# Attention of a four-layer transformer-like model in float32: output projection folded into the values, P times V tile by tile

### What does this kernel compute?

```
h = film(rmsnorm(x, norm1_w), cond, film1_w, film1_b)
Q = h @ q_w + q_b;  K = h @ k_w + k_b;  V = h @ v_w + v_b          # (2, 1024, 256)
attn = softmax(Q K^T / 16)                                         # (2, 1024, 1024)
x = x + (attn @ V) @ proj_w + proj_b
x = x + gelu(film(rmsnorm(x, norm2_w), ...) @ mlp_w1 + mlp_b1) @ mlp_w2 + mlp_b2
```

### Which lines change?

The weights of V are multiplied by those of the projection once, near the end of the first layer's MLP (stages wt and wv: six transpositions of 128x128 and six matmuls of 128x256), and v_b times proj_w is added to the row of proj_b. V then already holds projected values, so the stage pr has no matmul left. P times V gives tokens by features, tile by tile: eight matmuls of 128x256 with the turned probabilities as the stationary side, in a PA bank that VectorE empties, scaled by the reciprocal row sum, straight into x. The values are computed behind the first two score tiles, in PA banks (before: ahead of the scores, in PD banks). Tile t-2 is multiplied behind the turn of tile t; the multiplications of the last two tiles of a batch lie behind the turn of the next stage's tokens. The values and the probabilities before their turn lie at other places of R. Parts of ScalarE, of the numbering of the jobs, and the old functions that the listing above shows are left out here.

```diff
-SCHED += mlps(0, "m", {0: [None, ("ws", 1), ("yn", 1)]}, {NTILE - 1: [("h0", 0)]}) + [("h0", 1), ("lb", 0)]
-SCHED += [("n1", 0), ("qkv", 0), ("att", 0), ("ao", 0), ("n1", 1), ("qkv", 1), ("pr", 0), ("pn", 0), ("att", 1), ("ws", 2), ("ws", 3), ("ao", 1)]
-SCHED += mlps(1, "n2", {0: [None, ("pr", 1), ("pn", 1)], },
+SCHED += mlps(0, "m", {0: [None, ("ws", 1), ("yn", 1)]}, {NTILE - 1: [("h0", 0)], B * NTILE - 6: [("wt", 0)], B * NTILE - 4: [("wv", 0)]}) + [("h0", 1)]
+SCHED += [("n1", 0), ("qk", 0), ("lb", 0), ("att", 0), ("az", 0), ("n1", 1), ("ao", 0), ("qk", 1), ("pr", 0), ("pn", 0),
+          ("att", 1), ("ws", 2), ("az", 1)]
+SECOND = mlps(1, "n2", {0: [None, ("pr", 1), ("pn", 1)]},
               {NTILE: [("x2", 0)], NTILE + 1: [("a1", 0)], NTILE + 2: [("g", 0)], NTILE + 3: [("a2", 0)], NTILE + 4: [("f2", 0)],
                NTILE + 5: [("fn", 0)], NTILE + 7: [("n3", 0), ("qk3", 0), ("qk3", 1)],
                NTILE + 8: [("qk3", 2), ("qk3", 3)]})
+SCHED += SECOND[:1] + [("ws", 3), ("ao", 1)] + SECOND[1:]
...
+def attention(stage):
+
+    if stage == "att":
+        jobs = [("s", 0), ("s", 1)] + [("v", j) for j in range(TWO)]
+        for t in range(NT - 1):
+            jobs += [("t", t)] + [("s", t + 2)] * (t + 2 < NT) + [("o", t - 2)] * (t >= 2)
+        return jobs
+    return [("o", NT - 3), ("t", NT - 1)] if stage == "az" else [("o", NT - 2), ("o", NT - 1)]
...
-        by_dve = int(tag in ("qk3", "v3", "f2"))
+        by_dve = int(tag in ("wt", "wv", "v1", "o", "qk3", "v3", "f2"))
...
         QT = R[:, 8192:10240].rearrange("p (k t) -> p k t", k=KB)
         KT = R[:, 10240:12288].rearrange("p (k t) -> p k t", k=KB)
-        V = R[:, 12288:14336].rearrange("p (t d) -> p t d", t=NT)
+        V = R[:, 0:2048].rearrange("p (t d) -> p t d", t=NT)
+        PX = R[:, 4096:6144].rearrange("p (s n) -> p s n", s=2)
+        WVT = C2[:, 0:KB * D].rearrange("p (k n) -> p k n", k=KB)
+        VBC = S2[:, 0:KB * P].rearrange("p (k m) -> p k m", k=KB)
         PT = R[:, 16384:20480].rearrange("p (k q) -> p k q", k=NT)
-        OT = [flat(XN[:, b]).rearrange("p (k t) -> p k t", k=KB) for b in range(B)]
-
-        X2T = [OT[1], XT[:, 1]]
+        X2T = [flat(XN[:, 1]).rearrange("p (k t) -> p k t", k=KB), XT[:, 1]]
         GT = R[:, 14336:16384].rearrange("p (k t) -> p k t", k=KB)
         Y8 = R[:, 13824:13824 + 2 * QTOK].rearrange("p (s t) -> p s t", s=2)
...
             def att(b):
+                po.wait_ge(s_rowbias, 1)
                 for t in range(NT):
-                    po.wait_ge(s_max1, b * NT + t + 1)
+                    po.wait_ge(s_max1, b * NT + t // 2 + 1)
                     prebias(b, t, BC[:, BP, :])
 
...
+            def probs(b, t):
+                act.wait_ge(s_nmax, b * NT + t + 1)
+                act.activation(PX[:, t % 2, :], PDF[:, t % 2, :], ACT.Exp, bias=NMS[:, b, t:t + 1],
+                               scale=float(D) ** -0.5, accum_out=SM[:, b, t:t + 1]).then_inc(s_exp1, 1)
+
+            def probs_turned(b, t):
+                for s in range(2):
+                    act.activation(PT[:, 4 * s:4 * s + 4, (t % TPC) * P:(t % TPC + 1) * P],
+                                   bank(b, "p", t, s).rearrange("p (k q) -> p k q", k=4), ACT.Copy).then_inc(s_aev, 1)
+
+            def att(stage):
+                def f(b):
+                    for kind, t in attention(stage):
+                        if kind == "s":
+                            probs(b, t)
+                        elif kind == "t":
+                            probs_turned(b, t)
+                return f
 
...
+            def wt(b):
                 pe.wait_ge(s_wain, 32)
+                o = abank(b, "wt", 0)
+                for k in range(KB):
+                    for i in range(KB):
+                        m = pe.transpose(o[:, k * D + i * P:k * D + (i + 1) * P], WA[:, 2, i, k * P:(k + 1) * P], ident[:, :])
+                m.then_inc(s_afull, 1)
+                o = abank(b, "wt", 1)
+                for k in range(KB):
+                    m = pe.transpose(o[:, k * P:(k + 1) * P], BC[:, BV, k * P:(k + 1) * P], ident[:, :])
+                m.then_inc(s_afull, 1)
+
+            def wv(b):
+                evacuated(pe, b, "wt", 1)
+                o = abank(b, "wv", 0)
+                for i in range(KB):
+                    for k in range(KB):
+                        m = pe.matmul(o[:, i * D:(i + 1) * D], WVT[:, k, i * P:(i + 1) * P], WA[:, 3, k, :],
+                                      start=(k == 0), stop=(k == KB - 1))
+                m.then_inc(s_afull, 1)
+                o = abank(b, "wv", 1)
+                for k in range(KB):
+                    m = pe.matmul(o[:, 0:D], VBC[:, k, :], WA[:, 3, k, :], start=(k == 0), stop=(k == KB - 1))
+                m.then_inc(s_afull, 1)
+
+            def qk(b):
                 for name, w in (("q", 0), ("k", 1)):
                     for c in range(NC):
                         xt_ready(b, "n1", c)
                         for k in range(KB):
                             project(abank(b, name, c, k), WA[:, w], k * P, b, c, s_afull)
-                tokens_out(b, "v1", lambda k: XT[:, b, k, :], lambda k: WA[:, 2, k, :], KB, None)
-
-            def times_v1(b, c):
-                evacuated(pe, b, "p", (c + 1) * TPC - 1, 1)
-                for k in range(KB):
-                    o = abank(b, "o", c, k)
-                    for kt in range(NT):
-                        m = pe.matmul(o, V[:, kt, k * P:(k + 1) * P], PT[:, kt, :], start=(kt == 0), stop=(kt == NT - 1))
+
+            def scores(b, t):
+                if t == 0:
+                    evacuated(pe, b, "k", NC - 1, KB - 1)
+                if b * NT + t >= 2:
+                    pe.wait_ge(s_exp1, b * NT + t - 1)
+                for c in range(NC):
+                    for k in range(KB):
+                        m = pe.matmul(PDF[:, t % 2, c * HALF:(c + 1) * HALF], QT[:, k, t * P:(t + 1) * P],
+                                      KT[:, k, c * HALF:(c + 1) * HALF], start=(k == 0), stop=(k == KB - 1))
+                m.then_inc(s_sfull, 1)
+
+            def values(b, j):
+                if b == 0 and j == 0:
+                    evacuated(pe, 0, "wv", 0)
+                o = abank(b, "v1", j)
+                for u in range(2):
+                    t = 2 * j + u
+                    for k in range(KB):
+                        m = pe.matmul(o[:, u * D:(u + 1) * D], XT[:, b, k, t * P:(t + 1) * P], WA[:, 2, k, :],
+                                      start=(k == 0), stop=(k == KB - 1))
+                m.then_inc(s_afull, 1)
+
+            def probs_turn(b, t):
+                pe.wait_ge(s_exp1, b * NT + t + 1)
+                for s in range(2):
+                    o = abank(b, "p", t, s)
+                    for k in range(4):
+                        m = pe.transpose(o[:, k * P:(k + 1) * P], PX[:, t % 2, (4 * s + k) * P:(4 * s + k + 1) * P],
+                                         ident[:, :])
                     m.then_inc(s_afull, 1)
 
...
+            def times_v1(b, t):
+                evacuated(pe, b, "v1", TWO - 1)
+                evacuated(pe, b, "p", t, 1)
+                o = abank(b, "o", t)
+                for kt in range(NT):
+                    m = pe.matmul(o[:, 0:D], PT[:, kt, (t % TPC) * P:(t % TPC + 1) * P], V[:, kt, :],
+                                  start=(kt == 0), stop=(kt == NT - 1))
+                m.then_inc(s_afull, 1)
+
+            def att(stage):
+                def f(b):
+                    if stage == "att" and b == 0:
+                        pe.wait_ge(s_dev, sd[0])
+                    for kind, x in attention(stage):
+                        {"s": scores, "v": values, "t": probs_turn, "o": times_v1}[kind](b, x)
+                    if stage == "az":
+                        hold["d"] = lambda: pe.wait_ge(s_exp1, (b + 1) * NT)
...
...
+            def bank_of(*job):
+                n = AJ[job]
+                ve.wait_ge(s_afull, n + 1)
+                return PA[:, n % 4, :]
+
+            def wt(b):
+                ve.tensor_copy(WVT.rearrange("p k n -> p (k n)"), bank_of(b, "wt", 0)).then_inc(s_aevd, 1)
+                ve.wait_ge(s_zs, B * NC)
+                ve.tensor_copy(VBC.rearrange("p k m -> p (k m)"), bank_of(b, "wt", 1)[:, 0:KB * P]).then_inc(s_aevd, 1)
+
+            def wv(b):
+                ve.tensor_copy(WA[:, 2].rearrange("p k d -> p (k d)"), bank_of(b, "wv", 0)).then_inc(s_aevd, 1)
+                row = BC[:, BP, :]
+                ve.wait_ge(s_bin, 32)
+                ve.tensor_tensor(row, bank_of(b, "wv", 1)[:, 0:D], row, ALU.add).then_inc(s_aevd, 1)
+                evacuated(ve, b, "wv", 1)
+                ve.sem_inc(s_rowbias, 1)
+
+            def scores_max(b, t):
+                ve.wait_ge(s_sfull, b * NT + t + 1)
+                ve.tensor_reduce(NM[:, t:t + 1], PDF[:, t % 2, :], axis=AX_X, op=ALU.max, negate=True).then_inc(s_max1, 1)
+                ve.wait_ge(s_max1, b * NT + t + 1)
```

(93 more changed lines are left out.)

### What did one profiled run look like?

How to read it: one execution, slowest core, us unless ns; L and a number is a source line. 1 busy time by engine, 2 the same in 40 slices (tenths; PEclk the granted TensorE clock), 3 DMA queues, 4 the chain that set the end, 5 groups by cost and what they waited for, 6 DMA issues and landing times.

```text
span 961.0 us, 12529 instructions
## 1 busy us (share of the span) xinstructions
PE 882.2 (92%) x4692; PEld 503.6 (52%) x4692; DVE 642.5 (67%) x1113; ACT 433.5 (45%) x768; POOL 226.0 (24%) x384
## 2 busy tenths in 40 slices
PE   3798899999989898999998898999999999999992
PEld 0357688975444644688876544333333333333341
DVE  6697677762110622475382787999999999999476
ACT  1020323222233034223332223878888888888760
POOL 2822121220100110031021153023333332333411
PEclk9689899999999999999999997999999999999998
DMA  9432400030000000000018870040505234000111
GB/s 329 154 133 89 134 1 1 1 92 1 1 0 1 0 1 1 0 1 1 1 66 179 219 264 1 2 85 20 85 25 89 55 55 82 22 19 21 33 37 52
DMA packets 27835, 56.56 MB, mean 59 GB/s; under 512 B 6970, under 2 KB 14636, under 8 KB 27518
## 3 DMA queue, kind: packets, MB, share of 16 engines
q1 hardware_dynamic: 21056, 43.62, 17.4%
q0 software_dynamic: 6720, 12.15, 4.4%
HBM read 38.48 MB, written 14.91 MB: 56 GB/s over the span
## 4 chain that ended last, share of the span: by engine, by line
PE 83%; DVE 7%; ACT 3%; DMA 3%; issue 2%; POOL 0%; SPq 0%; DVEq 0%; ACTq 0%
PE PA L1273 14%; PE PA L1284 14%; PE PA L1090 9%; PE PD L1112 9%; PE PD L1255 6%; PE PA L1137 6%; PE PA L1026 6%; PE PD L1146 5%; PE PD L1035 3%; PE PA L1018 2%; DVE ST L1468 2%; PE PD L940 1%; PE PD L1026 1%; PE PD L1340 1%; DMA WQ<-in_l_w 1%
## 5 line engine op out<-in xcount | busy, mean ns | idle before, releaser
L1746 DVE TENSOR_REDUCE NMX<-PD 128x2 f32<-128x1024 f32 x256 | 302.2, 1220 | 27.6 <-PE PD L1255 23.2
L922 ACT ACTIVATE R<-PA 128x512 f32<-128x512 f32 x512 | 267.0, 603 | 71.5 <-PE PA L1273 69.8
L1273 PE MATMUL PA<-STKR 50*128 50x512 f32 x512 | 185.2, 454 | 3.6 <-ACT R L922 2.5
L1273 PEld LDWEIGHTS PA<-STKR 50*128 50x128 f32 x512 | 83.1, 188 | 151.6 <-ACT R L922 139.2
L1255 PE MATMUL PD<-STKR 48*128 48x512 f32 x512 | 149.2, 454 | 7.0 <-DVE NMX L1746 4.0
L851 ACT ACTIVATE R<-PA,VEC 128x512 f32<-128x512 f32 x64 | 43.8, 688 | 120.0 <-PE PA L1090 103.5
L1112 PE MATMUL PD<-WHR,HSR 128*128 128x256 f32 x512 | 94.7, 284 | 0.3 <-DVE WLR L1637 0.3
L1090 PE MATMUL PA<-XSR,WHR 128*128 128x512 f32 x256 | 82.2, 403 | 8.8 <-issue 7.2
L1112 PEld LDWEIGHTS PD<-WHR,HSR 128*128 128x128 f32 x512 | 82.1, 191 | 5.3 <-issue 1.5
L1255 PEld LDWEIGHTS PD<-STKR 48*128 48x128 f32 x512 | 61.9, 188 | 31.7 <-DVE NMX L1746 14.1
L1112 PE MATMUL PD<-WLR,HSR 128*128 128x256 f32 x256 | 72.4, 283 | 0.0
(11 more groups left out here) (245 smaller groups left out, 1089.0 us busy)
## 6 DMA issues: line engine op xcount, KB each, us to landing
STKR<-qk_terms SPq DMA_DIRECT2D x32, 384.0 KB, 8.9
R<-in_l_w SPq DMA_DIRECT2D x8, 1024.0 KB, 5.3
W<-in_w SPq DMA_DIRECT2D x4, 1024.0 KB, 10.0
qk_terms<-PARTS SPq DMA_DIRECT2D x8, 512.0 KB, 3.2
qk_terms<-PARTS POOLq DMA_DIRECT2D x8, 512.0 KB, 3.5
R<-in_wcond SPq DMA_DIRECT2D x1, 3584.0 KB, 11.4
S<-row_reciprocals POOLq DMA_DIRECT2D x56, 64.0 KB, 2.1
X<-in_x SPq DMA_DIRECT2D x4, 512.0 KB, 13.6
```

Of the source, the lines that this page charges most:

```text
L922: act.activation(PB[:, n % 2, j, :], PA[:, e % NEB, :], ACT.Exp).then_inc(s_exp3, 1)
L1273: pe.matmul(PA[:, e % NEB, :], KS[rows, slot(gg), jj, kt * P:(kt + 1) * P], QS[rows, slot(gg), jj, c * HALF:(c + 1) * HALF], start=True, s ...
L1746: ve.tensor_reduce(out, PD[:, o:o + NROW, :], axis=AX_X, op=ALU.max, negate=True).then_inc(s_mred, 1)
```

### How fast was the old version?

| what | before |
|---|---|
| median of three runs | 964.42 us (962.0 to 965.13) |
| profiled execution, its own time | 962.85 us |
| its span | 961.0 us |
| TensorE matmul busy | 882.2 us, 92% |
| VectorE busy | 642.5 us, 67% |
| ScalarE busy | 433.5 us, 45% |
| GpSimd busy | 226.0 us, 24% |
| mean granted TensorE clock | 0.969 |
| share of TensorE in the chain that ended last | 83% |

### What was predicted before the run?

The prediction took TensorE to bound this stretch: 15.4 us removed, 10.2 of waits filled and 2.0 of slow products, less 3.6 added and 2 of new waiting, make 22 us saved, giving 942 us, range 936 to 952.

### Faster or slower?

The edit saved 2.7% of the run time.

The changed kernel takes 938.19 us (median of four executions, 937.73 to 940.61) against 964.77 us for the kernel before beside it: a ratio of 0.973 with a 95% interval of 0.9699 to 0.9762, 26.6 us less.

The account below looks back on a forecast made before the run.

Parts of the forecast that it names:

- Removed matmuls: Projection matmuls gone from both batches: 6.9 us in batch 0 and 8.5 us in batch 1, together 15.4 us saved.
- The product of probabilities and values at its old pace in half-sized matmuls: P times V as 128 records of 256 a batch instead of 64 of 512, at unchanged pace: nil.
- The feared pace of 0.267 us: Strongest slower case: P times V at 0.267 us in all 256 records, 13 us more; chance of slower overall 0.02.
- Waits filled: TensorE's idle time at tile ends, between batches and ahead of the second MLP filled with work: 10.2 us saved.
- At the ends of the tiles: TensorE's wait for the last tile's maximum and exponential, 2.7 us in batch 1, same order in batch 0, filled.
- Between the batches: TensorE's 2.9 us wait behind VectorE's norm of batch 0, filled because the norm runs under batch 1's Q and K.
- The wait of 1.9 us ahead of the second MLP: TensorE's 1.9 us of waiting ahead of the second MLP, filled by the last two tiles' products.
- Slow products behind a wait: Half of P times V behind the first wait took 15.7 against 13.7 us, taken as slowed by it: 2.0 us saved.
- Added: Six matmuls of 256, 2.6 us, and six transpositions, about 1 us, for the fold: 3.6 us more.
- new waiting in the second MLP: Second MLP loses the projection covering VectorE's splits, and batch 1's statistics and norm queue there: estimated 2 us more.

### Why was the prediction right, and where its reasons were not?

The forecast was 942 us, in a range of 936 to 952, and faster with a chance of 0.95. The kernel took 938.2 us against 964.8: 26.6 us saved where 22 were forecast.

**The main cause** is twofold, and TensorE bounds both halves. The fold removes 32 fp32 matmuls of 128x256 at a cost of 6 matmuls and 6 short transpositions; with the old order of work all but kept, the folded kernel ran at 0.9854 of the time before, 14 us less. The new order fills the waits in which TensorE stood idle for VectorE and ScalarE, and brought the ratio on to 0.973, another 12 us. When the projection's matmuls were put back into the changed kernel, unused, it took 954.8 us, 16.6 more. From the start of Q and K of batch 0 to a block of the second MLP that both kernels have, which is the stretch meant below, the time fell from 232.1 to 204.2 us, and TensorE's waits in it from 11.9 to 2.2 us.

**Removed matmuls, 15.4 us forecast.** Right: 6.92 and 8.54 us are gone from the chain, and put back they took 6.91 and 6.91 us there, of which 12.1 us showed in the stretch, as they also covered short waits of the changed kernel. The 1.6 us between the two figures for batch 1 was a slow stretch of the kernel before (granted clock 0.83 between 397.3 and 407.5 us), not size.

**The product of probabilities and values at its old pace in half-sized matmuls, a term of nil.** Right: 128x256 ran at 0.216 us a record (16 records in 3.45 us), 128x512 at 0.429. The feared pace of 0.267 us was the slow stretch. Weight loads doubled in number and stayed hidden.

**Waits filled, 10.2 us forecast.** The sum held, as TensorE's waits in the stretch fell by 9.7 us net of the new ones, but two of its reasons were not whole. At the ends of the tiles 2.7 us a batch were to be filled by products of earlier tiles. With the products back in blocks of four tiles 1.9 us a batch came back and the kernel took 4.2 us more; the other 0.9 us went because a tile's product does not wait for the copies of other tiles. Between the batches 2.4 us went, and the forecast gave this to the norm running under Q and K. It does run there in the changed kernel, but with the last products put behind Q and K, and so the norm late again, TensorE still did not wait, because the values behind the scores covered it. And with the values put ahead of the scores the norm did not run under Q and K: VectorE's copies of the values stood ahead of it in the queue, and TensorE waited 3.4 us. Only with both undone, and the products in blocks of four tiles, was the old order all but back, at 949.4 us. That the norm's new place would have been enough by itself is an estimate from the trace, and no run shows it. The wait of 1.9 us ahead of the second MLP went as forecast; with the last two tiles' products ahead of the turned tokens again it was 2.2 us.

**Slow products behind a wait, 2.0 us forecast.** The 15.70 us became 13.8, as forecast, but that the wait was the cause is not shown. In the kernel before itself batch 1 had the same 2.7 us of idle time ahead of the same products, and they took 14.0 us at a granted clock of 1.00, where batch 0's had 0.89. With 1.9 us waits put back at the same places the products ran at full pace in both batches.

**Added, 3.6 us forecast for the fold and 2 us for new waiting in the second MLP.** The fold took 3.25 us in the chain. The waiting was 0.44 us: this is the term that was mis-sized. Statistics and norm of batch 1 do stand in VectorE's queue with no projection to cover them, but TensorE has five blocks of the MLP, 6.7 us, ahead of the first that needs VectorE's splits of the hidden values, and VectorE was late only for one later block.

Together the stretch, less the fold, gained 24.7 us, 2.7 over the forecast: 1.6 from that waiting, 0.35 from the fold, 0.5 from a wait ahead of Q and K of batch 1 that I had not counted, and 0.2 over the other terms. The remaining 1.9 us of the 26.6 lie outside it. The profiled executions, in which the spans differ by 22.2 us only, show the changed kernel 2.8 us slower behind the stretch: 4.1 us lost on the way into the last layer, where its matmuls ran at half the clock for a while, and 1.4 us regained later. Its other three executions were 2 to 3 us faster than the profiled one. What makes that part fall one way or the other stayed open.

### What carries over to other kernels?

Where one engine carries the chain nearly without a break, a linear map behind a product of probabilities and values can go into the value weights for the price of one small matmul, and the gain is about the map's own matmul time, read off the chain, less that price: here 15.5 and 3.25 us, and 14 us measured with the product's new shape. Filling a wait is to be counted over the queue of the engine that causes it: work whose data are ready still waits behind a copy that was put ahead of it, and a wait can stay covered when the filler one had in mind is taken away, because another lies there too. A product in smaller tiles also shortens the wait ahead of it, as it needs fewer copies.

### What did the runs show of the hardware?

The granted clock of TensorE after a short wait was not the same for the same wait. In the kernel before, each batch had 2.7 us of idle time among the transpositions ahead of its second products, and the same 32 records behind it took 15.70 us in batch 0 and 14.00 in batch 1 (columns: stretch, us, busy us of TensorE's matmuls, of its weight loads, VectorE, ScalarE, GpSimd, then the granted clock):

```profile
279.25:294.94 15.69, 15.69 (x34) 6.94 (x35) 0.00 (x0) 0.60 (x1) 0.00 (x0) 0.89 0.00 0
379.65:393.65 14.00, 14.00 (x34) 6.30 (x35) 4.49 (x2) 4.14 (x3) 0.00 (x0) 1.00 0.01 1
```

With a wait of 2.2 us ahead of the second MLP the next 30 records ran at a granted clock of 1.00 in one folded kernel (products in the old order, values behind the scores), some 7.2 us, and at 0.80 in another (values ahead as well), 8.71 us. The first kernel's rows, the wait and what follows, and then the other's behind its wait, which looks the same (386.0 to 390.0 us: TensorE busy for 1.80 of 4.00 us):

```profile
382.30:386.30 4.00, 1.79 (x18) 1.58 (x16) 2.73 (x6) 2.79 (x4) 0.00 (x0) 1.00 0.01 2
386.30:394.00 7.70, 7.70 (x37) 6.52 (x38) 5.88 (x18) 3.93 (x5) 0.78 (x4) 1.00 0.00 0
...
389.95:398.70 8.75, 8.75 (x32) 7.06 (x33) 6.76 (x23) 4.04 (x5) 1.72 (x5) 0.80 0.00 0
```

The clock has the two levels 1.2 and 2.4 GHz, so 0.80 means that part of that stretch ran at the lower one. The Trainium skill, TensorE: Matmul & The Clock Gate, section What's actually happening, says that the window in which activity is judged runs freely, so that the place of a change of clock varies with how work falls into it; the two kernels fit this, but no run here shows the window itself.

The same shows on the way into the last layer, where TensorE waits for a transfer in each kernel. Behind that wait four records of 128x512 took 1.93 us in the kernel before and 3.73 in the changed one, which does the same work at that place, at granted clocks of 1.00 and 0.50. The rows are the first matmuls behind the wait, with its length in brackets, the four records in the chain, and the stretch around them, first of the kernel before:

```profile
523.08 0.50 PE L1255 MATMUL PD<-STKR 48*128 48x512 f32 x2 [2.98 <-DMA STKR<-qk_terms]
524.56 1.93 PE PA L1026 x4
524.50:526.50 2.00, 2.00 (x10) 0.76 (x6) 0.34 (x1) 0.38 (x1) 0.00 (x0) 1.00 1.03 154
```

```profile
497.62 0.80 PE L1278 MATMUL PD<-STKR 48*128 48x512 f32 x2 [2.51 <-DMA STKR<-qk_terms]
500.24 3.73 PE PA L1035 x4
500.20:504.00 3.80, 3.80 (x10) 1.26 (x6) 0.00 (x0) 0.38 (x1) 0.00 (x0) 0.50 1.02 155
```

The clock stayed high behind the longer wait, 2.98 us, and was low behind the shorter, 2.51 us. From the block that ends the stretch of 232.1 and 204.2 us to the end the profiled executions took 522.7 us before, 525.5 changed, and 527.2 with the projection put back: up to 4.5 us between kernels that do the same work there. Not all of it is the clock, as with the projection put back one transfer on that way took 5.36 us against 3.41 in the kernel before. Differences of that size are not to be read as the effect of an edit elsewhere, unless the edited stretch itself shows them.
